# Running key-value states of linear attention: one block of column-tiled matmuls instead of three full-array visits

### What is the reference?

```python
def step(carry, inp):
    kv, z = carry
    qt, kt, vt = inp
    kv = kv + jnp.einsum('bhd,bhe->bhde', kt, vt)
    z = z + kt
    num = jnp.einsum('bhd,bhde->bhe', qt, kv)
    den = jnp.einsum('bhd,bhd->bh', qt, z) + EPS
    return ((kv, z), num / den[..., None])
...
x = _layernorm(x + attention(x, Wq, Wk, Wv, Wo))
h = jnp.concatenate([x, -x], axis=-1)
h = jax.nn.relu(s0 * (h @ w0)) * 2
h = jax.nn.relu(s1 * (h @ w1)) * 2
x = _layernorm(x + s2 * (h @ w2))
```

### What was edited?

The three visits become one, after the whole of hidden2(2). The PSUM tile has a slice for each of the three states and holds only the 32x32 blocks of the pairs of heads: 128 partitions x 3 states x 2 groups x 32 columns. One matmul per chunk, group and pair writes its 32 partitions; its right-hand side is repeated over all later states, so chunk 0 is added to three states (96 columns), chunk 1 to two (64), chunk 2 to one (32). One VectorE operation masks the tile and spreads it into all of `kv_sb`. In the opening all three states are likewise formed at once, where the first was.

```diff
--- before.py
+++ after.py
@@ -158,8 +158,10 @@
         s_ps = ctx.enter_context(nc.psum_tensor("s_ps", [P, PAIRS, 512], F32))
         proj_ps = [att_ps[0][:], att_ps[1][:], s_ps[:, 0, :], s_ps[:, 1, :]]
         h1_ps = [ffn_ps[0][:], ffn_ps[1][:], s_ps[:, 2, :], s_ps[:, 3, :]]
-        open_kv = ffn_ps[0][:, 0:G * P].rearrange("p (g t) -> p g t", g=G)
-        num_v = kv_v = att_ps[1][:, 0:G * P].rearrange("p (g t) -> p g t", g=G)
+        KV = (C - 1) * G
+        open_kv = ffn_ps[0][:, 0:KV * 2 * DH].rearrange("p (c g e) -> p c g e", c=C - 1, g=G)
+        kv_v = att_ps[1][:, 0:KV * 2 * DH].rearrange("p (c g e) -> p c g e", c=C - 1, g=G)
+        num_v = att_ps[1][:, 0:G * P].rearrange("p (g t) -> p g t", g=G)
 
 
         wk_in = [sem("wk_in0"), sem("wk_in1")]
@@ -200,8 +202,8 @@
         s_full = tally("s_full", C)
         s_done = tally("s_done", 2 * C)
         num_full = tally("num_full", C)
-        kv_full = tally("kv_full", C - 1)
-        kv_ready = tally("kv_ready", C - 1)
+        kv_full = tally("kv_full", 1)
+        kv_ready = tally("kv_ready", 1)
         den_ready = tally("den_ready", G)
         rden_ready = tally("rden_ready", C)
         attn_ready = tally("attn_ready", C)
@@ -429,30 +431,31 @@
                 pe.matmul(ps[:], blocks_r[:], z_high[:, g, :], start=True, stop=False)
                 pe.matmul(ps[:], blocks_r[:], z_low[:, g, :], start=False, stop=True).then_inc(att_full.sem, 1)
 
-            def state(b, c):
+            def states(b):
+
+
+                pe.wait_ge(den_ready.sem, den_ready.at(b, G))
+                pe.wait_ge(v_ready.sem, v_ready.at(b, C - 1))
+                pe.wait_ge(kt_ready.sem, kt_ready.at(b, G))
+                sum_kv(kv_v)
+
+            def sum_kv(ps):
+                for c in range(C - 1):
+                    for g in range(G):
+                        for a in range(PAIRS):
+                            v = vpad[:, c, g * PAIRS + a, :].rearrange("p (q e) -> p q e", e=DH)[:, 0:4:3, :]
+                            rows = slice(2 * DH * a, 2 * DH * (a + 1))
+                            mm = pe.matmul(ps[rows, c:C - 1, g, :].rearrange("p c (q e) -> p c q e", e=DH),
+                                           k_tok[:, c, g * P + 2 * DH * a:g * P + 2 * DH * (a + 1)],
+                                           v.unsqueeze(1).to_broadcast([P, C - 1 - c, 2, DH]),
+                                           start=(c == 0 and g == 0), stop=True, skip_group_check=True)
+                mm.then_inc(kv_full.sem, 1)
+
+            def weigh(b, c):
 
 
                 if c == 0:
-                    pe.wait_ge(den_ready.sem, den_ready.at(b, G))
-                    pe.wait_ge(v_ready.sem, v_ready.at(b, C - 1))
-                else:
-                    pe.wait_ge(kv_ready.sem, kv_ready.at(b, c))
-                pe.wait_ge(kt_ready.sem, kt_ready.at(b, G))
-                sum_kv(c, kv_v)
-
-            def sum_kv(c, ps):
-                for g in range(G):
-                    v = vpad[:, c, g * PAIRS:(g + 1) * PAIRS, :].rearrange(
-                        "p a (q e) -> p a q e", e=DH)[:, :, 0:4:3, :]
-                    mm = pe.matmul(ps[:, g, :], k_tok[:, c, g * P:(g + 1) * P], v,
-                                   start=(c == 0 and g == 0), stop=True, skip_group_check=True)
-                mm.then_inc(kv_full.sem, 1)
-
-            def weigh(b, c):
-
-
-                if c == 0:
-                    pe.wait_ge(kv_ready.sem, kv_ready.at(b, C - 1))
+                    pe.wait_ge(kv_ready.sem, kv_ready.at(b, 1))
                     pe.wait_ge(v_ready.sem, v_ready.at(b, C))
                 else:
                     pe.wait_ge(attn_ready.sem, attn_ready.at(b, c))
@@ -565,20 +568,15 @@
                 opening_scores(1, 0)
                 pe.wait_ge(wo_in, 16)
                 project_out(0, 0)
-                pe.wait_ge(k_kept, 2)
-                sum_kv(0, open_kv)
+                pe.wait_ge(k_kept, C - 1)
+                sum_kv(open_kv)
                 opening_scores(1, 1)
                 opening_weigh(1)
                 opening_scores(2, 0)
-                pe.wait_ge(kv_ready.sem, kv_ready.at(0, 1))
-                sum_kv(1, open_kv)
                 project_out(0, 1)
                 opening_scores(2, 1)
                 opening_weigh(2)
                 opening_scores(3, 0)
-                pe.wait_ge(kv_ready.sem, kv_ready.at(0, 2))
-                pe.wait_ge(k_kept, C - 1)
-                sum_kv(2, open_kv)
                 project_out(0, 2)
                 opening_scores(3, 1)
                 opening_weigh(3)
@@ -606,7 +604,7 @@
                 if c == 0:
                     pe.wait_ge(v_ready.sem, v_ready.at(0, C))
                 else:
-                    pe.wait_ge(kv_ready.sem, kv_ready.at(0, c))
+                    pe.wait_ge(kv_ready.sem, kv_ready.at(0, 1))
                     pe.wait_ge(attn_ready.sem, attn_ready.at(0, c))
                     weigh_state(c)
                 for g in range(G):
@@ -645,15 +643,10 @@
                     denominator(b, 4, 0)
                     denominator(b, 5, 1)
                 hidden2(f, 1)
-                if att:
-                    state(b, 0)
-                hidden2(f, 2, 0, FT // 2)
-                if att:
-                    state(b, 1)
-                hidden2(f, 2, FT // 2)
+                hidden2(f, 2)
                 if att:
                     scores_free(b, f)
-                    state(b, 2)
+                    states(b)
                     scores(0)
                 hidden2(f, 3)
                 for c in range(C):
@@ -933,10 +926,13 @@
                 dve.wait_ge(num_full.sem, num_full.at(b, c + 1))
                 dve.tensor_tensor(attn[:], num_v, den[:, :, c * P:(c + 1) * P], ALU.mult).then_inc(attn_ready.sem, 1)
 
-            def keep_state(b, c, ps=kv_v):
-                dve.wait_ge(kv_full.sem, kv_full.at(b, c + 1))
-                dve.tensor_tensor(kv_sb[:, c, :, :], ps, blocks[:].unsqueeze(1).to_broadcast([P, G, P]),
-                                  ALU.mult).then_inc(kv_ready.sem, 1)
+            def keep_states(b, ps=kv_v):
+
+                dve.wait_ge(kv_full.sem, kv_full.at(b, 1))
+                dve.tensor_tensor(kv_sb[:].rearrange("p c g (a e) -> p (c g) a e", a=PAIRS),
+                                  ps.rearrange("p c g e -> p (c g) e").unsqueeze(2).to_broadcast([P, KV, PAIRS, 2 * DH]),
+                                  blocks[:].rearrange("p (a e) -> p a e", a=PAIRS).unsqueeze(1)
+                                  .to_broadcast([P, KV, PAIRS, 2 * DH]), ALU.mult).then_inc(kv_ready.sem, 1)
 
             def statistics(b, c, r, st, mv, step_):
 
@@ -1010,7 +1006,7 @@
                 opening_mask(1, 0, 0)
                 dve.tensor_copy(blocks_r[:], blocks[:]).then_inc(blocks_ready, 1)
                 norm1(0, 0)
-                keep_state(0, 0, open_kv)
+                keep_states(0, open_kv)
                 opening_mask(1, 1, 0)
                 for c in range(1, C):
                     invert(0, c)
@@ -1018,7 +1014,6 @@
                     if c < C - 1:
                         opening_mask(c + 1, 0, 0)
                         normalise1(0, c - 1)
-                        keep_state(0, c, open_kv)
                         norm1(0, c)
                         low_x1(0, c - 1)
                         opening_mask(c + 1, 1, 0)
@@ -1064,12 +1059,10 @@
                     invert(b, 0)
                 low(f, 1, 1)
                 if att:
-                    keep_state(b, 0)
                     invert(b, 1)
-                    keep_state(b, 1)
                 low(f, 1, 2)
                 if att:
-                    keep_state(b, 2)
+                    keep_states(b)
                     mask_scores(b, 0, 0)
                     mask_scores(b, 0, 1)
                     invert(b, 2)
```

### What did one profiled run look like?

How to read it: one execution, slowest core, us unless ns; L and a number is a source line. 1 busy time by engine, 2 the same in 40 slices (tenths; PEclk the granted TensorE clock), 3 DMA queues, 4 the chain that set the end, 5 groups by cost and what they waited for, 6 DMA issues and landing times.

```text
span 1103.7 us, 24166 instructions
## 1 busy us (share of the span) xinstructions
PE 1086.0 (98%) x9174; PEld 655.2 (59%) x9174; DVE 764.5 (69%) x1374; ACT 457.8 (41%) x823; POOL 206.5 (19%) x461
## 2 busy tenths in 40 slices
PE   8899999999999999999999999999999999999998
PEld 4456556565565655656565565655656556565654
DVE  6767678576776767767676775767857677676752
ACT  6751714417153271623617145180541715326131
POOL 2411302122030210302103021120212203021011
PEclk9999999999999999999999999999999999999999
DMA  7111202112021120201202011120211202120010
GB/s 220 35 53 35 76 14 56 39 43 67 14 57 38 52 57 24 57 33 52 52 26 83 5 52 52 34 76 14 57 38 48 62 14 57 38 57 14 10 29 20
DMA packets 90655, 51.34 MB, mean 47 GB/s; under 512 B 63120, under 2 KB 82320, under 8 KB 90640
## 3 DMA queue, kind: packets, MB, share of 16 engines
q1 hardware_dynamic: 90640, 51.14, 16.9%
HBM read 28.45 MB, written 8.39 MB: 33 GB/s over the span
## 4 chain that ended last, share of the span: by engine, by line
issue 66%; PE 16%; POOL 10%; DVE 5%; ACT 1%; POOLq 1%; DVEq 0%; ACTq 0%
PE ffn_ps L527 5%; PE att_ps L351 4%; POOL zc L1135 3%; POOL rs L1149 3%; PE ffn_ps L511 3%; PE s_ps L360 2%; POOL z_low L1140 2%; DVE zc L915 1%; POOL rs L1146 1%; DVE kf L909 1%; DVE qf L909 1%; DVE y L985 1%; POOL s_sb L1181 0%; PE s_ps L420 0%; PE att_ps L546 0%
## 5 line engine op out<-in xcount | busy, mean ns | idle before, releaser
L511 PE MATMUL ffn_ps<-h,w 128*128 128x512 f16 x2048 | 472.5, 379 | 0.0
L511 PEld LDWEIGHTS ffn_ps<-h,w 128*128 128x128 f16 x2048 | 193.2, 98 | 223.5 <-issue 17.3
L976 DVE SCALAR_TENSOR_TENSOR h<-ffn_ps,h 128x512 f16<-128x512 f32 x192 | 128.0, 680 | 136.8 <-ACT h L761 135.9
L761 ACT ACTIVATE h<-ffn_ps 128x512 f16<-128x512 f32 x192 | 109.9, 590 | 230.0 <-PE ffn_ps L511 229.4
L922 DVE TENSOR_TENSOR s_sb<-s_ps,causal 128x1024 f32<-128x1024 f32 x120 | 143.8, 1219 | 17.5 <-PE s_ps L409 17.5
L743 ACT ACTIVATE x1p<-x 128x256 f16<-128x256 f32 x64 | 26.6, 416 | 305.1 <-DVE x L961 305.1
L1146 POOL TENSOR_TENSOR rs<-mv,consts 128x1 f32<-128x1 f32 x64 | 12.5, 196 | 624.8 <-DVE mv L947 624.8
L527 PE MATMUL ffn_ps<-w,h 128*128 128x256 f16 x1024 | 117.1, 273 | 3.5 <-DVE y L985 3.5
L928 DVE RECIPROCAL den<-den 128x256 f32<-128x256 f32 x64 | 111.7, 1745 | 7.1 <-ACT den L733 7.1
L527 PEld LDWEIGHTS ffn_ps<-w,h 128*128 128x128 f16 x1024 | 98.9, 98 | 21.1 <-DVE y L985 7.6
L934 DVE TENSOR_TENSOR attn<-att_ps,den 128x256 f32<-128x256 f32 x64 | 27.2, 425 | 76.0 <-PE att_ps L473 75.9
(11 more groups left out here) (96 smaller groups left out, 1367.2 us busy)
## 6 DMA issues: line engine op xcount, KB each, us to landing
xt_sb<-x_t_dram SPq DMA_DIRECT2D x32, 256.0 KB, 2.9
xw_sb<-x_w_dram SPq DMA_DIRECT2D x16, 512.0 KB, 4.5
x_sb<-x_dram SPq DMA_DIRECT2D x64, 128.0 KB, 2.0
out_dram<-y SPq DMA_DIRECT2D x64, 128.0 KB, 1.7
h<-k_dram SPq DMA_DIRECT2D x1, 1024.0 KB, 8.9
x1t<-x1p SPq DMA_TRANSPOSE x64, 2.5
h<-k_dram SPq DMA_DIRECT2D x1, 512.0 KB, 6.3
kt_half<-k_half SPq DMA_TRANSPOSE x30, 2.8
```

The costliest lines, as they stand in the source:

```text
L511: mm = pe.matmul(ps[:], w1[:, d, m * P:(m + 1) * P], h1[:, h, d, :], start=(d == 0 and h == 0), stop=(d == FT - 1 and h == 1))
L761: act.activation(to[:, 0, m, :], of, ACT.Relu).then_inc(high_ready.sem, 1)
L976: dve.scalar_tensor_tensor(out=to[:, 1, m, :], in0=of, scalar=0.0, in1=to[:, 0, m, :], op0=ALU.max, op1=ALU.subtract).then_inc(low_ready.s ...
```

### What were the times without the change?

| | before |
|---|---|
| median of 3 runs | 1106.29 us (1105.44 to 1106.7) |
| profiled execution, its time | 1105.5 us |
| its span | 1103.7 us |
| PE busy | 1086.0 us (98%), 9174 matmul records |
| PEld busy | 655.2 us (59%) |
| DVE busy | 764.5 us (69%), 1374 instructions |
| ACT busy | 457.8 us (41%) |
| POOL busy | 206.5 us (19%) |
| granted clock, mean | 0.997 |

### What was predicted before the run?

TensorE was taken to bound the kernel where the change acts. Savings of 0.3 to 2.6 us in 15 passes and about +0.3 us in the opening were summed to about -1.5 us: 1104.5 us, range 1099.0 to 1109.5 us.

### Faster or slower?

The edit saved 0.75% of the run time.

| | before | after |
|---|---|---|
| median | 1105.57 us (1104.96 to 1106.7, 6 runs) | 1096.8 us (1096.33 to 1100.47, 6 runs) |
| ratio, 95% interval | | 0.9925 [0.9911, 0.9939] |
| span of the profiled execution | 1103.7 us | 1097.4 us |
| matmul records | 9174 | 9750 |

The account below looks back on a forecast made before the run.

Parts of the forecast that it names:

- TensorE bounds the loop: In the repeated loop the three state visits are not waits but hold TensorE 1.42 us in each of 15 passes.
- streaming alone would be 0.64 us: State block in each pass: 48 records on four column tiles side by side, counting only their columns, take 0.64 us.
- A floor of 22 to 25 ns per record: State block: issue and weight load cost each record at least 22 to 25 ns, so 48 take 1.05 to 1.2 us.
- The term mis-sized: State block in the loop: tiling saves 0.02 to 0.17 us per pass, 0.3 to 2.6 us in 15 passes.
- parting hidden2 costs nothing: In the loop before the change, the two halves of hidden2 lose nothing by being parted by a state visit.
- VectorE off the path: One VectorE operation replaces three of 0.397 us, at most 1.2 us later; the first weigh needing it is seven microseconds on.
- The opening at +0.3 us: Opening: two short state visits go, a 0.5 us wait for the first state grows; about +0.3 us net.
- The other side: State block: records cannot go under 32 ns, 0.32 us more per pass, kernel at 1111 us; slower overall given 0.20.
- the columns counting fully: State block: if the columns of its records count fully, the kernel ends near 1099 us; no separate chance given.
- The main sum: Whole kernel: 0.3 to 2.6 us saved in 15 passes and about +0.3 us in the opening, about -1.5 us.

### Why was the prediction wrong: a floor per record that isn't there?

The main cause of the gain: four column tiles of 32 columns stream side by side, so that the state work of a pass, which held TensorE for 1.42 us as twelve records on the whole array, holds it for 0.90 us as 48 small ones, entry included. The pass shrinks from 67.34 to 66.82 us, 7.8 us in 15 passes, and by the traces the opening by about 0.7 us more; together 8.5 us, where the medians show 8.8 us (1105.57 to 1096.8 us, ratio 0.9925 [0.9911, 0.9939], which is 8.3 us). The prediction had 1104.5 us and a range from 1099.0 to 1109.5 us, and the time fell below it.

- **That TensorE bounds the loop and a block there counts in full** was right. What the state block lost, 1.42 - 0.90 = 0.52 us, the pass lost as well.
- **That streaming alone would be 0.64 us** was right, and it was the largest part of the cost. The block of 48 records took 0.81 us, and 0.09 us to get in; of the 0.17 us beyond the streaming some 0.11 us are the way out, the rest is spread over the rounds.
- **A floor of 22 to 25 ns per record** was the step that failed. It put 48 records at 1.05 to 1.2 us and the block, with its ends, at 1.25 to 1.4 us. It was estimated from 32 records of 128 columns that took 1.02 us. But those are eight rounds of four, a round of 128 columns takes about 0.109 us there, and 8 x 0.109 = 0.87 us are columns; the other 0.15 us are the ends. That row held no information on a floor, since its columns explain it, and I read one out of it. The changed kernel's records start 6.7 ns apart within a round, and a round of 32 columns takes 0.032 us, 8 ns for each record. With all 48 records cut to 32 columns (which leaves out the summing over the chunks), with the same number of records and loads, the block fell from 0.81 to 0.56 us and the kernel to 1093.91 us; under a floor of 22 to 25 ns neither block could be under 1.05 us. The term mis-sized was 0.02 to 0.17 us saved per pass; it measured 0.52 us.
- **A floor per matmul by the pages.** The Trainium skill, TensorEngine Tiling (Array Packing), Instruction Overhead, states about 60 cycles of overhead for each matmul, so that one with few columns takes as long as one with 60. Taken per record, an estimate from it (60 cycles at 2.4 GHz are 25 ns) is 48 x 25 ns = 1.2 us. By that rule the trace doesn't agree, at 8 ns per record; it could hold only per tile, as 32 ns pass between two records of one tile. The Trainium skill, TensorE: Matmul & The Clock Gate, Measured speedup vs the span model, puts packed tiles at the time of one matmul and about 4 ns for each further tile. The trace agrees in kind, with 6.7 ns.
- **That parting hidden2 costs nothing** was right: with the six whole-array matmuls moved into one visit after the second block of hidden2 (which leaves out the summing over the chunks), the kernel took 1105.28 us, ratio 1.0 [0.9989, 1.001], and its pass was 67.34 us as before. With tiles it is different, since every visit then pays 0.10 us to get into them and about 0.1 us to get out at its end. With the tiles alone and three visits left the kernel took 1100.06 us and its pass 67.00 us: 0.34 of the 0.52 us are the tiles, 0.18 us the joining of their visits.
- **VectorE off the path** was right. Its one operation took 0.95 us where three took 1.2 us; the masks were done at 748.53 us of the profile, the weigh that needs them began at 751.77, and no wait for the states appears in the loop.
- **The opening at +0.3 us** had the wrong sign. The wait for the first state grew from 0.5 to 0.7 us, as forecast, but the wait for GpSimd behind it shrank from 0.84 to 0.32 us. The two later visits were on the path: with the opening alone put back to three visits the stretch from the first visit to the last chunk's weigh took 16.52 us, against 15.80 us with the new one. The whole kernel took 1097.35 us so, too near to 1096.8 us for the medians to show it.
- **The other side** (1111 us, at 32 ns per record whatever its columns) did not come: the largest cost of a record, averaged over a round, was 0.106 us / 4 = 27 ns, in the first round with 96 columns, and with 32 columns in every record it was 8 to 13 ns, where columns alone would give 7. My case for the columns counting fully, near 1099 us, was the right mechanism, set too high and given too little weight. By its own terms, 0.64 us of streaming and 0.2 us of ends, the block takes 0.84 us, 0.58 us less than before; 15 passes save 8.7 us of the 1106.29 us forecast from, and the kernel ends at 1097.6 us, or 1097.9 us with the opening. The range began at 1099.0 us and so left this case out. The main sum was loose as well: 0.3 to 2.6 us saved and 0.3 us lost in the opening leave 0 to 2.3 us, near 1105.1 us, and not 1104.5.

### What carries over to other kernels?

Before you take a fixed cost per instruction from a block, subtract what its columns explain: a block that is bound by columns shows no floor. On column tiles count rounds, not records: here a round over four tiles cost its columns plus a few ns, and each block of tiles about 0.2 us of ends, so cut the work to the blocks that matter, put it on four tiles, and join the visits. Joining visits on the whole array brought nothing in a pass, since the float32 matmuls and those of hidden2 followed each other there without a gap. When you name a rival mechanism, add it up from its own terms and let the range hold the result.

### What did the runs show of the hardware?

- Four float32 records on the four column tiles, each with its own 128x32 weight load, start 6.7 ns apart, and a round of 32 columns repeats every 0.032 us; with 32 columns in every record, 48 loads and 48 matmul records on tiles went through in 0.56 us. The prediction had counted the weight load into its floor per record; no such cost shows.
- A right-hand side repeated by a stride of zero (v for three, two and one later states) streamed at the rate of its columns, 0.082 us per round of 96.
- In the profiled execution of the changed kernel the granted clock of 40 to 50 us was 0.66: it fell to half rate (1.2 instead of 2.4 GHz) near 42.9 us and came back before 50 us. TensorE had idled 1.63 us before 40.92 and 0.70 us before 42.27, waiting for other engines. The same idle times, 1.73 and 0.70 us, stand in the trace of the kernel with the opening alone put back, where the clock stayed at 1.00 there, so they do not decide it alone; what does is not shown. The eight float32 records there took 6.30 us against 3.70 us at the full clock in the profile of before. Without these 2.6 us the profiled execution, 1099.33 us, would be at 1096.7 us, where four of the six runs lie (1096.3 to 1097.0 us, at a mean clock of 0.998 or more). The profile of before lost less: its clock was 0.66 from 35 to 40 us.
